# A macaron block's last attention step, drain and last routing in an order of their own, and four result buffers for the experts

### What does this kernel compute?

```python
def ffn(x):        # 8 experts, 4096 tokens of 128, capacity 256 slots an expert
    t = layer_norm(x, gamma, beta)
    logits = t @ gate.T                             # [4096, 8]
    top1, prob = argmax(logits), softmax(logits)
    rank = number of earlier tokens with the same top1
    keep = rank < capacity
    h = gelu(dispatch(t, top1, rank) @ wi)          # [8, 256, 512]
    y = h @ wo                                      # [8, 256, 128]
    return x + prob[top1] * keep * y[top1, rank]

def attn(x):       # 16 batches of 256 tokens, 16 heads of 64
    q, k, v = x @ w_q, x @ w_k, x @ w_v
    z = softmax(q @ k.T / 8) @ v
    return x + concat(z) @ w_o

x = x + 0.5 * ffn(norm(x))
x = x + attn(norm(x))
x = x + 0.5 * ffn(norm(x))
```

### What does the change do?

Step 7 of the last super-batch, the drain and the last routing get a function `tail` of their own on every engine, and the loop no longer runs two super-batches further. In it the choice of the experts of super-batch 6 stands ahead of the last maxima on DVE, the last units are transposed into banks and copied into tiles of their own, and the last copy, add, statistics and token transposes go by halves or by tiles. The filler matmuls of the drain are other and more: 2, 16 and 4 of 128 columns in place of 3 of 512. The slot's base is computed from the maximum that chose the expert, in place of a product and a sum with a constant; this holds for every routing. The experts' result buffers are four in place of two, in memory of `shared[0]`.

```diff
-WAIT_X, WAIT_ROWS, WAIT_X1, WAIT_NORM = 5, (11, 8), 10, 3
+WAIT_X, WAIT_ROWS, WAIT_X1 = 5, (11, 8), 10
+WAIT_O, WAIT_NORM, WAIT_PICK = 2, 16, 4
...
-        eid = [sb(f"eid{i}", [P, 2], I32) for i in range(2)]
-        eres = [sb(f"eres{i}", [P, 2, D]) for i in range(2)]
+        eid = [sb(f"eid{i}", [P, 2], I32) for i in range(ERING)]
+        eres = [shared[0][:, i * 2 * D:(i + 1) * 2 * D].rearrange("p (c d) -> p c d", c=2) for i in range(ERING)]
...
+        probT_last = [[w[:, h * 2 * SEQ:(h + 1) * 2 * SEQ].rearrange("p (j q) -> p j q", j=2) for h in range(2)]
+                      for w in (wv, rt[0]("tokT", 0)[:].rearrange("p n q -> p (n q)"))]
+        row_last = shared[0][:, ERING * 2 * D:ERING * 2 * D + BT * ROW].rearrange("p (t r) -> p t r", r=ROW)
+
+        def probT_of(b, u, h):
+
+            return probT_last[u % 2][h] if (b, u // 2) == (NSB - 1, NS - 1) else probT[u % 2][h]
...
-            dve.wait_ge(s["hot_ready"], i + 1)
-            nc.vector.tensor_tensor(r("bsel", i)[:], r("hot", i)[:], ebase[:].unsqueeze(1).to_broadcast([P, n, NE]),
-                                    ALU.mult).then_inc(fin, 1)
             dve.wait_ge(s["exl_ready"], i + 1)
             nc.vector.tensor_reduce(r("den", i)[:], r("exl", i)[:], AX.X, ALU.add).then_inc(fin, 1)
+            dve.wait_ge(fin, b + 1)
+            nc.vector.reciprocal(r("rden", i)[:], r("den", i)[:]).then_inc(fin, 1)
             dve.wait_ge(fin, b + 2)
-            nc.vector.tensor_reduce(r("base", i)[:], r("bsel", i)[:], AX.X, ALU.add).then_inc(fin, 1)
-            nc.vector.reciprocal(r("rden", i)[:], r("den", i)[:]).then_inc(fin, 1)
-            dve.wait_ge(fin, b + 4)
...
+            nc.vector.scalar_tensor_tensor(r("d1", i)[:], r("cmax", i)[:], -float(CAP), r("rank", i)[:], ALU.mult,
+                                           ALU.add).then_inc(s["slot"], 1)
...
+            nc.vector.scalar_tensor_tensor(r("dest", i)[:], r("over", i)[:], float(SLOTS), r("d1", i)[:], ALU.add,
+                                           ALU.add).then_inc(s["dest_ready"], 1)
...
-            rows, par = ein[E % 4], E % 2
-            if E >= 2:
-                dve.wait_ge(eres_out[par], 32 * (E // 2))
+            rows, par = ein[E % 4], E % ERING
+            if E >= ERING:
+                dve.wait_ge(eres_out[par], 32 * (E // ERING))
...
+        LOGITS_LAST = PJ[:, 0:BT * NE].rearrange("p (n e) -> p n e", e=NE)
+        RANKS_LAST = Z[:, 0:(BT + 1) * NE].rearrange("p (n e) -> p n e", e=NE)
+        T_BANKS = {2 * NS - 3: SC[0], 2 * NS - 2: SC[1]}
+
+        def t_banks(b, u):
+
+            return T_BANKS.get(u, PT) if b == LAST else PT
+
+        def z_bank(b, s):
+            return SC[0][0] if (b, s) == LAST_STEP else Z
...
-        def run(eng, batch):
-
-            for b in range(NSB + 2):
+        LAST = NSB - 1
+        LAST_STEP = (LAST, NS - 1)
+
+        def run(batch, tail):
+
+            for b in range(NSB):
                 batch(b, b % 2)
+            tail(LAST, NS - 1, LAST % 2)
+
+        def steps_of(b):
+
+            return range(NS - 1) if b == LAST else range(NS)
...
+            def tail(b, s, par):
+                n = BT
+                normalise(b, 2 * s)
+                normalise(b, 2 * s + 1)
+                pool.wait_ge(R[1]["x_done"], b)
+                pool.wait_ge(R[1]["dest_ready"], b)
+                route_scatter(pool, 1, b - 1)
+                rstd, vars_ = rt[1]("rstd", b), rt[1]("vars", b)
+                pool.wait_ge(last_var, 1)
+                nc.gpsimd.tensor_tensor(rstd[:, n:2 * n], vars_[:, n:2 * n], mhalf[:, 0:n], ALU.pow) \
+                    .then_inc(last_rst, 1)
+                pool.wait_ge(last_vare, 1)
+                nc.gpsimd.tensor_tensor(rstd[:, 0:n], vars_[:, 0:n], mhalf[:, 0:n], ALU.pow) \
+                    .then_inc(R[1]["rstd_ready"], 1)
+                pool.wait_ge(R[1]["x_done"], b + 1)
+                pool.wait_ge(R[1]["dest_ready"], b + 1)
+                route_scatter(pool, 1, b)
...
+            def tail(b, s, par):
+                for i in range(2):
+                    for h in range(2):
+                        exps(b, 2 * s + i, h)
+                z_high(b, s - 2)
+                probT_even(b, 2 * s - 2)
+                probT_even(b, 2 * s - 1)
+                probT_even(b, 2 * s)
+                residual(1, b - 1, x2, range(2, 4))
+                z_high(b, s - 1)
+                probT_even(b, 2 * s + 1)
+                z_high(b, s)
+                act.wait_ge(o_part, NV)
+                for h in range(2):
+                    nc.scalar.activation(oT[:, 2 * h:2 * h + 2, :].rearrange("p t d -> p (t d)"),
+                                         PJ[:, h * SEQ:(h + 1) * SEQ], ACT.Copy).then_inc(oT_half, 1)
+                for h, bank in enumerate((SC[0][1], PT[0])):
+                    act.wait_ge(R[1]["tT_ps"], b + h + 1)
+                    nc.scalar.activation(rt[1]("tokT", b)[:, 2 * h:2 * h + 2, :].rearrange("p n q -> p (n q)"),
+                                         bank[:, 0:SEQ], ACT.Identity, bias=bcol[:], scale=gcol[:]) \
+                        .then_inc(last_tT, 1)
+                residual(1, b, x2, range(0, 2))
+                route_exp(1, b)
+                residual(1, b, x2, range(2, 4))
...
+            def tail(b, s, par):
+                r, n = rt[1], BT
+                route_pick(dve, 1, b - 1)
+                maxima(b, 2 * s)
+                maxima(b, 2 * s + 1)
+                inverse_sums(b, 2 * s)
+                route_weight(dve, 1, b - 1)
+                probT_odd(b, 2 * s - 2)
+                inverse_sums(b, 2 * s + 1)
+                read_ranks(dve, 1, b - 1, RANKS)
+                probT_odd(b, 2 * s - 1)
+                z_low(b, s - 2)
+                probT_odd(b, 2 * s)
+                route_final(dve, 1, b - 1)
+                z_low(b, s - 1)
+                probT_odd(b, 2 * s + 1)
+                z_low(b, s)
+
+                mv, vars_, rstd, row = r("mv", b), r("vars", b), r("rstd", b), r("row", b)
+                dve.wait_ge(R[1]["x_done"], b)
+                for h in range(2):
+                    two = slice(2 * h, 2 * h + 2)
+                    dve.wait_ge(o_back_half, h + 1)
+                    nc.vector.tensor_tensor(x2[:, two, :], SC[1][h][:, 0:SEQ].rearrange("p (t d) -> p t d", d=D),
+                                            x1y[par][:, two, :], ALU.add).then_inc(added_half, 1)
+                    dve.wait_ge(added_half, h + 1)
+                    for j in range(2 * h, 2 * h + 2):
+                        ins = nc.vector.bn_stats(r("st", b)[:, j, :], x2[:, j, :])
+                    ins.then_inc(last_stats, 1)
+                dve.wait_ge(last_stats, 2)
+                for j in range(n):
+                    ins = nc.vector.bn_aggr(mv[:, j, :], r("st", b)[:, j, :])
+                ins.then_inc(last_moments, 1)
+                dve.wait_ge(last_moments, 1)
+                nc.vector.tensor_scalar(vars_[:, n:2 * n], mv[:, :, 1], 1.0 + EPS, EPS * EPS, ALU.mult,
+                                        ALU.add).then_inc(last_var, 1)
+                nc.vector.tensor_scalar(vars_[:, 0:n], mv[:, :, 1], EPS, None, ALU.add).then_inc(last_vare, 1)
+                nc.vector.tensor_copy(row[:, :, ROW_ID], tokid[:, seq(b)]).then_inc(R[1]["id_set"], 1)
+                dve.wait_ge(last_rst, 1)
+                for j in range(n):
+                    nc.vector.tensor_scalar(row[:, j, 0:D], x2[:, j, :], mv[:, j, 0:1], rstd[:, n + j:n + j + 1],
+                                            ALU.subtract, ALU.mult).then_inc(last_tok, 1)
+                dve.wait_ge(R[1]["rstd_ready"], b + 1)
+                nc.vector.tensor_scalar(r("amul", b)[:], rstd[:, 0:n], 0.5, 1.0, ALU.mult,
+                                        ALU.add).then_inc(R[1]["aff"], 1)
+                nc.vector.scalar_tensor_tensor(r("cadd", b)[:], rstd[:, 0:n], -0.5, mv[:, :, 0], ALU.mult,
+                                               ALU.mult).then_inc(R[1]["aff"], 1)
+                route_delta(dve, 1, b, LOGITS_LAST)
+                route_pick(dve, 1, b)
+                route_weight(dve, 1, b)
+                read_ranks(dve, 1, b, RANKS_LAST)
+                dve.wait_ge(R[1]["scattered"], b * n * 16)
+                route_final(dve, 1, b)
...
             def pe_z(b, s):
                 k = step_of(b, s)
-                pe.wait_ge(pT_even, at(b, 2 * s) + 2)
-                pe.wait_ge(pT_odd, at(b, 2 * s) + 2)
+                bank = z_bank(b, s)
+                halves = b == LAST and s >= NS - 2
+                if not halves:
+                    pe.wait_ge(pT_even, at(b, 2 * s) + 2)
+                    pe.wait_ge(pT_odd, at(b, 2 * s) + 2)
                 pe.wait_ge(v_ready, NS * b + BT * (s // BT + 1))
                 if not is_step0(b, s):
-                    pe.wait_ge(z_lo, k)
+                    pe.wait_ge(z_lo, k if bank is Z else k - 1)
                 for i in range(2):
+                    if halves:
```

(121 more changed lines are left out.)

46 lines of the change are left out of this document (19 added, 27 removed).

### Where does the old version spend its time?

How to read it: one execution, slowest core, us unless ns; L and a number is a source line. 1 busy time by engine, 2 the same in 40 slices (tenths; PEclk the granted TensorE clock), 3 DMA queues, 4 the chain that set the end, 5 groups by cost and what they waited for, 6 DMA issues and landing times.

```text
span 746.3 us, 15933 instructions
## 1 busy us (share of the span) xinstructions
PE 681.7 (91%) x5450; PEld 534.4 (72%) x5450; DVE 525.4 (70%) x1416; ACT 526.0 (70%) x1598; POOL 372.4 (50%) x253
## 2 busy tenths in 40 slices
PE   5881986899999999999999999999999999996793
PEld 3840964777777877777777777777877877774493
DVE  6871524777788788788878787887788786873351
ACT  2660323888888888888888898788888888881231
POOL 4676441544454464647445654645474455543243
PEclk9575999899999999999999999999999999999797
DMA  9972250000000010010001000100000000000230
GB/s 253 336 224 66 68 160 25 14 2 15 1 2 1 2 58 2 1 30 31 1 2 45 8 1 1 39 1 1 16 10 1 1 18 5 1 2 18 75 86 25
DMA packets 37662, 30.76 MB, mean 41 GB/s; under 512 B 4138, under 2 KB 34557, under 8 KB 37584
## 3 DMA queue, kind: packets, MB, share of 16 engines
q1 hardware_dynamic: 32192, 23.14, 10.7%
q0 software_dynamic: 4096, 5.94, 2.3%
q10 hardware_dynamic: 1296, 0.69, 0.3%
HBM read 15.40 MB, written 18.97 MB: 46 GB/s over the span
## 4 chain that ended last, share of the span: by engine, by line
PE 78%; POOL 5%; DVE 5%; issue 5%; DMA 4%; ACT 2%; POOLq 0%; DVEq 0%; SPq 0%; ACTq 0%
PE Z L1127 16%; PE PT L1105 15%; PE SC L1091 13%; PE SC L1074 6%; PE SC L1075 4%; PE SC L1076 4%; POOL disp L352 3%; PE PJ L1138 2%; PE SC L1113 2%; PE PJ L1140 2%; PE PJ L1139 2%; PE SC L1115 2%; PE SC L1114 2%; PE PJ L413 1%; ACT shared L729 1%
## 5 line engine op out<-in xcount | busy, mean ns | idle before, releaser
L621 POOL TENSOR_TENSOR shared<-shared,rsum 128x1024 f32<-128x1024 f32 x128 | 239.9, 1895 | 213.8 <-DVE rsum L914 213.7
L729 ACT ACTIVATE shared<-SC,nbias 128x256 f32<-128x256 f32 x512 | 235.0, 482 | 67.1 <-DVE nbias L905 67.1
L905 DVE TENSOR_REDUCE nbias<-SC 128x2 f32<-128x512 f32 x256 | 160.3, 684 | 10.6 <-PE SC L1091 8.5
L1105 PEld LDWEIGHTS PT<-ident,shared 128*128 128x128 f32 x1024 | 119.2, 141 | 21.0 <-issue 5.6
L1105 PE MATMUL PT<-ident,shared 128*128 128x128 f32 x1024 | 133.8, 274 | 0.0
L729 ACT ACTIVATION_READ_ACCUMULATOR shared<-SC,nbias 128x1 f32 x512 | 109.3, 213 | 0.0
L921 DVE COPY X<-PT 128x512 f32<-128x512 f32 x128 | 87.4, 683 | 7.5 <-PE PT L1105 7.5
L739 ACT ACTIVATE X<-PT 128x512 f32<-128x512 f32 x128 | 82.0, 641 | 15.1 <-PE PT L1105 15.1
L1091 PE MATMUL SC<-kTh,qTh 64*128 64x256 f32 x512 | 79.4, 306 | 2.2 <-DVE kTl L900 2.0
L914 DVE RECIPROCAL rsum<-sums 128x4 f32<-128x4 f32 x128 | 22.7, 177 | 72.8 <-ACT shared L729 72.8
L1091 PE MATMUL SC<-kTh,qTl 64*128 64x256 f32 x512 | 72.7, 280 | 0.0
(11 more groups left out here) (163 smaller groups left out, 1391.7 us busy)
## 6 DMA issues: line engine op xcount, KB each, us to landing
disp<-empty SPq DMA_DIRECT2D x8, 516.0 KB, 7.1
wqk<-disp SPq DMA_DIRECT2D x12, 258.0 KB, 2.8
X<-in_x_dram SPq DMA_DIRECT2D x4, 512.0 KB, 7.4
ewo<-in_wo_dram SPq DMA_DIRECT2D x8, 256.0 KB, 6.8
x_dram<-shared SPq DMA_DIRECT2D x4, 512.0 KB, 5.6
X<-in_wi_dram SPq DMA_DIRECT2D x8, 256.0 KB, 6.1
shared<-x_dram SPq DMA_DIRECT2D x8, 256.0 KB, 2.9
out_dram<-r_row SPq DMA_DIRECT2D x8, 256.0 KB, 2.3
```

Of the source, the lines that this page charges most:

```text
L621: nc.gpsimd.tensor_tensor(v, v, bc(rsum[q][:], SEQ), ALU.mult).then_inc(prob_ready, 1)
L729: ins = nc.scalar.activation(prob[u % 4][:, h, c, :], SC[u % 2][h][:, c * SEQ:(c + 1) * SEQ], ACT.Exp, bias=nbias[u % 4][:, k:k + 1], accu ...
L905: nc.vector.tensor_reduce(nbias[u % 4][:, 2 * h:2 * h + 2], SC[u % 2][h][:].rearrange("p (c k) -> p c k", c=2), AX.X, ALU.max, negate=True ...
L1105: ins = nc.tensor.transpose(PT[h][:, j * SEQ + c * P:j * SEQ + (c + 1) * P], prob[u % 4][:, h, c, j * P:(j + 1) * P], ident[:])
```

### What were the times without the change?

| what | value |
|---|---|
| time, median of 3 runs (range) | 749.81 us (749.25 to 750.61) |
| profiled execution, its own time | 748.07 us |
| its span | 746.3 us |
| PE busy | 681.7 us (91%) |
| DVE busy | 525.4 us (70%) |
| ACT busy | 526.0 us (70%) |
| POOL busy | 372.4 us (50%) |
| 560 to 655 us: PE busy of 95.00 us | 95.00 us, granted clock 1.00 |
| 672 to 704.5 us: PE busy of 32.50 us | 23.85 us, granted clock 0.84 |
| 704.5 to 746.3 us: PE busy of 41.80 us | 28.45 us, granted clock 0.89 |

### What was expected?

TensorE bounds attention; chains of waits set the time at the first expert stage's end and in the drain. Some 1.6 us from buffers and 5.4 us from the drain, total 7.0 us, gave 743.0 us, range 740.3 to 745.8.

### Did it help?

The kernel now needs 0.86% less time.

The kernel after the change takes 743.24 us (median of 4 runs, 742.89 to 743.62) where the kernel before takes 749.53 us (median of 4 runs, 749.07 to 750.61). The ratio is 0.9914, with a 95% interval of 0.9897 to 0.9931: the change is faster by 6.3 us. The profiled execution after took 742.89 us, with a span of 741.1 us.

What follows compares the result with a forecast made beforehand.

Steps and rivals of the forecast that it cites:

- last step to the end of the projection: Drain: reciprocal, transposes and output projection wait less, last Z near 675.1 us instead of 676.86; 2.3 us in sum.
- halves, variance, power, first row: Drain: halved copy, add and statistics 0.2 us, smaller power on GpSimd 0.6 us, one operation for the variance 0.4 us.
- transposes, copy and logits by tile: Last routing: these run tile by tile behind the rows, saving 1.8 of some 3.3 us that followed.
- removed base operations: Drain and last routing: the base operations taken out were to give 0.1 us.
- end of the first experts, four buffers: End of first expert stage: VectorE's scatter waits vanish, last scatter and reload of x1 some 1.6 us earlier.
- attention keeps its length: Attention: TensorE is busy without a gap, so small operations saved on other engines should not show there.
- The strongest way to the other side: Drain: clock falls before 689 us, 16 fillers (3.8 us) double and block work, later stages start slower: about 752 us.

### Why was the prediction right?

The forecast was 743.0 us, and the kernel takes 743.24 us, 6.3 us less than before at a ratio of 0.9914 (0.9897 to 0.9931). **The main cause is the drain and last routing in their new order.** From the first scores of the last attention step to the first expert's rows the profiled execution took 42.27 us before and 36.67 after. The new drain with the old two buffers took the same 36.66 us there and had a ratio of 0.9937 (0.9918 to 0.9955) to the kernel before; four buffers without the new drain had 0.9986 (0.9958 to 1.0013), which is not told from no change.

The way the gain comes about was in the main forecast rightly; that the number came within 0.3 us is in part luck. The sum gave 742.8 us (749.81 less 7.0), attention lost 2.17 us in the pair of traces where the forecast had nothing, and single kernels scatter by 3 to 8 us: the four executions of the kernel before in this comparison had a median of 749.53 us, 26 later ones 747.27 us.

Point by point, with the terms of the sum:

| term | forecast | measured in the traces |
|---|---|---|
| last step to the end of the projection | 2.3 us | 2.19 us (18.38 to 16.19) |
| halves, variance, power, first row | 1.2 us | 1.27 us (5.83 to 4.56) |
| transposes, copy and logits by tile | 1.8 us | 1.94 us (4.74 to 2.80) |
| removed base operations | 0.1 us | 0.14 us (3.02 to 2.88) |
| end of the first experts, four buffers | 1.6 us | 1.45 us in the pair of traces, but 1.2 us on average, see below |
| attention keeps its length | 0 | 2.17 us lost in the pair of traces |

1. *The last step.* The forecast named the shared bank, the wait for a whole step and the early high part, and the last Z near 675.1 us. Z came at 675.90 us with a last step that began 0.70 us late, so this was right to 0.1 us. Of the 2.19 us, 1.31 us come from Z going by halves and the projection starting on the high part: with these two alone taken back this stretch took 17.50 us, in place of 16.19. The remaining 0.88 us are the order and the banks together; how they divide was not tried.

2. *The logits.* The forecast gave all of the 1.8 us for the transposes, their copy and the logits to running tile by tile. That was half of it, and the number was right for an incomplete reason. With the transposes, their copy and the logits put back one behind the other the stretch took 3.79 us, so the overlap is worth 0.99 us. With only the drain's filler matmuls taken out it took 3.70 us, so the clock is worth 0.90 us: the four logit matmuls took 1.89 us at a granted clock of 0.50, and 1.14 us at 1.00. The two make 1.89 of the 1.94 us. That the filler is what holds the clock is borne out by all traces: in the three without the drain's new filler the logit matmuls took 1.86 to 1.89 us, in the five with it they took 1.06 to 1.14 us. The forecast had read the clock of 0.50 in that stretch and used it only as a threat. It was also part of the time to be won.

3. *The buffers.* The mechanism was right: the two waits of VectorE for scatters, 2.54 and 3.26 us, are gone in every run with four buffers. The size, 1.6 us, is neither borne out nor refuted. From the load of the first experts' rows to the first copy of yT (the input rows of attention, transposed) the two traces with two buffers took 48.78 and 48.27 us, and the six with four buffers 45.95 to 48.28, mean 47.32: 1.2 us less on average, with a scatter of 2.3 us. The time of the buffers alone, with an interval of 0.9958 to 1.0013, allows anything from 3.1 us faster to 1.0 us slower; at the same mean granted clock it was an estimated 1.5 us faster (0.9 to 2.1).

4. *Attention keeps its length.* Here the forecast left out a term. From the first yT copy to the last step the kernel before took 545.14 us and the one after 547.31. The instructions there are the same but for the base operations; the granted clock is not. It was low (0.50 of 2.4 GHz, so 1.2 GHz) from 119.0 to 122.5 and from 132.6 to 139.5 us before, and from 116.3 to 126.6 and from 133.4 to 140.3 us after: 10.2 us in all before and 17.1 after. All eight traces bear out that this is the cause. Put in order of their time at 0.50, they took 544.92 us (6.3 us at 0.50), 543.81 (6.8), 544.57, 545.14 and 545.38 (10.2), 546.43 (13.7), 547.31 and 547.40 (17.1).

Why the low stretches differ in length is open. Four buffers alone had 10.2 us as before, so the buffers don't always lengthen them; but all three longer cases have four buffers, and with two buffers there are only two traces. With 12 filler matmuls in place of 10 ahead of attention TensorE idled 0.43 us before the first transposes, the clock stayed at 1.00 through the first projections, and the stretch took 543.81 us. In the seven other traces it idled 1.82 to 2.34 us there, and in all seven the clock fell within 3.1 us of the idle time's end. That the idle time lets the clock fall is thus supported by seven traces against one, with no second trace of the longer filler. The Trainium skill, "TensorE: Matmul & The Clock Gate", section "What's actually happening", says that the throttled state is the default, that activity releases it, and that the monitor is not started with the kernel, so that the point of the change moves from run to run. The traces agree in that the point moves: two kernels apart by the result buffers alone, with 36.66 and 36.67 us for the drain, went into the second experts at 0.50 in one and at 1.00 in the other, and took 31.68 and 29.33 us for them.

5. *The strongest way to the other side* was that the filler stands in front of real work when the clock falls early. It did not happen in the change: the clock was 1.00 from 684 to 689 us, and the filler is part of the reason; the 16 matmuls took 3.74 us, as forecast. It did happen, in small, when the routing was put back into one piece: four filler matmuls took 1.75 us at the low clock in place of 1.14, and the slots behind them came 0.4 us late. The 752 us named for this case was not worked out from terms, and the slowest execution of any kernel with the new drain took 747.06 us.

The sum of the terms was 7.0 us, the measured gain 6.3 us. The pair of profiled executions shows 5.2 us in the span, because the profiled one of before, at 748.07 us, was faster than the median of its kernel. What is missing from 7.0 is of the size of points 3 and 4, and no finer division is supported: the traces differ by up to 3.6 us in attention and 2.7 us in the second experts, mostly with the clock.

### What carries over to other kernels?

A loop that drains itself by leaving out what isn't valid keeps the waits of the steady state, where every other stretch hides them. In the drain nothing hides them: an order of its own, with halves and tiles as soon as they are ready, saved 5.6 of 42.3 us here with nearly the same work on every engine. And where a serial stretch has short matmuls, read the granted clock of that stretch first: half of the gain of one term here (0.90 of 1.94 us) came from filler that kept it up. But filler that is too long stands in front of the work once the clock has fallen, so it has to be sized for the low clock or kept well short of the gap.

### What did the runs show of the hardware?

The granted clock had only its two levels, 1.00 and 0.50, in all stretches that lie between two changes. After nearly the same idle time it stayed at 0.50 for 3.4 us in one trace and for 10.2 us in another, at the same place of the same instructions (the entry of attention, 2.21 us of idle TensorE before and 2.15 after). It also fell at 132.6 us of the kernel before, behind three us in which TensorE was busy for 1.16. Over the eight traces attention takes about a third of a microsecond more for each microsecond at 0.50 (an estimate: 543.81 us with 6.8 us at 0.50, 547.40 with 17.1), less than the half that a stretch of nothing but matmuls would lose, presumably since part of it is waiting for other engines. The effect on a stage was larger than I had allowed for: the second expert stage took 29.33 us with its first experts at full clock and 31.68 us with them at half. A change that moves a stage by a microsecond can't be judged by the length of the stage behind it in a single trace.
